# The last product of an attention-and-MLP kernel by one level of Strassen's scheme

### What does this kernel compute?

```python
xn = layernorm(x)                                   # x: 4 x 8192 x 2048
q, k, v = xn @ Wq.T, xn @ Wk.T, xn @ Wv.T
attn = (q * cumsum(k * v, axis=seq) * denom) @ Wo.T
hidden = sigmoid(xn @ quant(w1).T) * (xn @ quant(w2).T)    # 5632 wide
out = x + attn + hidden @ quant(w3).T               # quant: to -1, 0, 1
```

### What was edited?

One level of Strassen's scheme replaces the last product. A group's two halves of rows, and the two halves of the 60 chunks, make four quarters of activations, `11`, `12`, `21`, `22`. Seven products M1 to M7 of 30 chunks replace eight. A pass covers a group and 512 of 1,024 columns of either half of the output (`NF` = 2), so there are 8 passes. A product has 10 units of 3 chunks, and a unit is 12 matmuls. Seven combinations of weights per pair of chunks are made by VectorE while the MLP's chunks are made, and stored. Five of the seven products need a sum of two quarters of activations; VectorE makes it a unit at a time into a ring of four buffers (`Ar`). Each product is added from PSUM to one or two of the output's quarters, which are kept as float32 in `Yr`, and `x` is loaded into `Yr` ahead. ScalarE's queue issues the loads of `x` besides the stores. Weights come in units of 3 chunks into a ring of 12. Line breaks and lines that matter less are cut:

```diff
-FQ = 4
+KH = KC // 2
...
+def pair_tiles(i):
+    return [("wo", i), ("wo", i + NWO)] if i < NWO else [("w3", i - NWO), ("w3", i - NWO + HC // 2)]
...
+PRODUCTS = [
+    ("M3", ("11", None, None), (("12", ALU.add), ("22", ALU.add))),
+    ("M5", ("11", "12", ALU.add), (("12", ALU.add), ("11", ALU.subtract))),
+    ("M1", ("11", "22", ALU.add), (("22", ALU.add), ("11", ALU.add))),
+    ("M6", ("21", "11", ALU.subtract), (("22", ALU.add),)),
+    ("M2", ("21", "22", ALU.add), (("22", ALU.subtract), ("21", ALU.add))),
+    ("M4", ("22", None, None), (("21", ALU.add), ("11", ALU.add))),
+    ("M7", ("12", "22", ALU.subtract), (("11", ALU.add),)),
+]
...
+NG = 4
+NF = 2
+UN = KH // 3
+SUMMED = [i for i in range(NPR) if PRODUCTS[i][1][1]]
...
+FINAL = [(1, "12"), (4, "22"), (5, "21"), (6, "11")]
+ACC0 = {"12": 0, "22": 4, "21": 0, "11": 8}
+NEXT_X = {"12": ("21", 0), "22": ("22", 1), "21": ("12", 1), "11": ("11", 1)}
+FIRST = {("M3", "12"), ("M3", "22"), ("M5", "11"), ("M2", "21")}
...
-    s_w = nc.dram_tensor("s_w", [FQ, 128, KC * 512], BF16, kind="Internal").ap()
+    s_w = nc.dram_tensor("s_w", [NF, NPR, 128, KH * 512], BF16, kind="Internal").ap()
...
+        wab = page(1, 2)
+        wa, wb = page(1), page(2)
+        ws3, ws4 = SR[:, 4 * D:4 * D + 1024], SR[:, 4 * D + 1024:5 * D]
+        ws67 = page(6)
+        ws1 = SR[:, 7 * D:7 * D + 1024]
...
+        Wr = [SR[:, 8 * D + i * 1536:8 * D + (i + 1) * 1536] for i in range(10)] + [
+            SR[:, 3 * D + i * 1536:3 * D + (i + 1) * 1536] for i in range(2)]
+        Ar = [SR[:, D:D + 1536], SR[:, D + 1536:D + 3072], SR[:, 5 * D:5 * D + 1536],
+              SR[:, 6 * D:6 * D + 1536]]
+        Yr = ([BR[:, i * 1024:(i + 1) * 1024].bitcast(F32) for i in range(6)]
+              + [XB[:, 30 * D + i * 1024:30 * D + (i + 1) * 1024].bitcast(F32) for i in range(4)]
+              + [SR[:, i * 1024:(i + 1) * 1024].bitcast(F32) for i in range(2)])
...
+        def unit(g, fp, i, j):
+            return ((g * NF + fp) * NPR + i) * UN + j
+        def sum_index(g, fp, i, j):
+            return ((g * NF + fp) * len(SUMMED) + SUMMED.index(i)) * UN + j
+        def added(g, fp, i, sub=0, k=0):
+            done = (g * NF + fp) * 4 * sum(len(x[2]) for x in PRODUCTS)
+            return done + 4 * sum(len(x[2]) for x in PRODUCTS[:i]) + sub * len(PRODUCTS[i][2]) + k
+        def raw(qd, c, n):
+            o = (int(qd[0]) - 1) * KC + (int(qd[1]) - 1) * KH + c
+            return XB[:, o * 512:(o + n) * 512]
...
+            q.wait_ge(comb_st, 16 * NPR * KH)
...
-                if n >= 16:
-                    m = n - 16
-                    q.wait_ge(d_pe, d_index(m // (KU * FQ), m // KU % FQ, 1, m % KU))
-                elif n == 13:
-                    h_stored(q, NP + NU)
-                q.dma_start(out=Wr[n % 16], in_=s_w[fq, :, k * D:(k + 1) * D]
-                            ).then_inc(wl[n % 16], 16)
...
+            def h_load(g, qd, k):
+                half, c = int(qd[0]) - 1, (int(qd[1]) - 1) * KH + 6 * k
...
+                    i = {"11": 3, "21": 4, "12": 6, "22": 6}[qd]
+                    q.wait_ge(a_sum, sum_index(g - 1, NF - 1, i, 2 * k + 1) + 1)
+                    if qd == "11":
+                        q.wait_ge(wu_pe, unit(g - 1, NF - 1, 0, 2 * k + 1) + 1)
+                    if qd == "22":
+                        q.wait_ge(wu_pe, unit(g - 1, NF - 1, 5, 2 * k + 1) + 1)
+                q.dma_start(out=raw(qd, 6 * k, 6),
+                            in_=hs[2 * g + half, :, c * 512:(c + 6) * 512]).then_inc(hl[qd][k], 16)
...
+            h_after = {}
+            for g in range(NG - 1):
+                last = unit(g, NF - 1, 0, 0) + 12
+                for k in range(5):
+                    for qd, at in (("11", 40 + 4 * k), ("12", 62 + 2 * k), ("22", 64 + 3 * k),
+                                   ("21", 78 + 3 * k)):
+                        h_after.setdefault(last + at, []).append((g + 1, qd, k))
...
+            for n in range(12):
+                w_load(n)
+            for qd in ("11", "12", "21", "22"):
+                for k in range(5):
+                    h_load(0, qd, k)
+            for n in range(12, NG * NF * NPR * UN):
+                w_load(n)
+                for x in h_after.get(n, []):
+                    h_load(*x)
...
+            for g in range(NG):
+                for fp in range(NF):
+                    for i, (_, (qa, qb, _), _) in enumerate(PRODUCTS):
+                        p = (g * NF + fp) * NPR + i
+                        half = p % 2
+                        if p < 2:
+                            t.wait_ge(sg_d, NU - 2 + 2 * p)
+                            t.wait_ge(h_d, NP + NU - 2 + 2 * p)
+                        for j in range(UN):
+                            n = unit(g, fp, i, j)
+                            t.wait_ge(wl[n % 12], 16 * (n // 12 + 1))
+                            if qb:
+                                m = sum_index(g, fp, i, j)
+                                t.wait_ge(a_sum, m + 1)
+                                a = Ar[m % 4]
+                            else:
+                                if fp == 0 and j % 2 == 0:
+                                    t.wait_ge(hl[qa][j // 2], 16 * (g + 1))
+                                a = raw(qa, 3 * j, 3)
+                            for c in range(3):
                                 for sub in range(4):
+                                    if j == 0 and c == 0 and p >= 2:
+                                        t.wait_ge(y_d, added(0, (p - 2) // NPR, (p - 2) % NPR, sub + 1))
+                                    mm = t.matmul(bank(half * 4 + sub),
+                                                  a[:, c * 512 + sub * 128:c * 512 + (sub + 1) * 128],
+                                                  Wr[n % 12][:, c * 512:(c + 1) * 512],
+                                                  start=(j == 0 and c == 0),
+                                                  stop=(j == UN - 1 and c == 2))
+                                    if j == UN - 1 and c == 2 and sub < 3:
+                                        mm.then_inc(m_pe, 1)
+                            mm.then_inc(wu_pe, 1)
...
+            def wo_sums(i, tb):
+                fa, fb = Fr[F_POS[("wo", i)] % 4], Fr[F_POS[("wo", i + NWO)] % 4]
+                if tb == 5:
+                    f_wait(v, ("wo", i))
+                    f_wait(v, ("wo", i + NWO))
+                    v.tensor_copy(wa[:, 0:1024], fa[:, 0:1024])
+                    v.tensor_copy(wb[:, 1024:2048], fb[:, 1024:2048])
+                    v.tensor_tensor(ws3, fa[:, 1024:2048], fb[:, 1024:2048], ALU.subtract)
+                elif tb == 6:
+                    v.tensor_tensor(ws4, fb[:, 0:1024], fa[:, 0:1024], ALU.subtract)
+                    v.tensor_tensor(ws67[:, 0:1024], fa[:, 0:1024], fa[:, 1024:2048], ALU.add)
+                elif tb == 7:
+                    v.tensor_tensor(ws67[:, 1024:2048], fb[:, 0:1024], fb[:, 1024:2048], ALU.add)
+                    v.tensor_tensor(ws1, fa[:, 0:1024], fb[:, 1024:2048], ALU.add).then_inc(comb_d, 1)
+            def w3_sums(i, tb):
+                if tb == 5:
+                    quantise("w3", i - NWO, 2, wa, raw_d)
+                elif tb == 6:
+                    quantise("w3", i - NWO + HC // 2, 2, wb, raw_d)
+                elif tb == 7:
+                    both = wab.rearrange("p (a s w) -> p a s w", a=2, s=2)
+                    v.tensor_tensor(ws67.rearrange("p (a w) -> p a w", a=2), both[:, :, 0, :],
+                                    both[:, :, 1, :], ALU.add)
+                    v.tensor_tensor(ws3, wa[:, 1024:2048], wb[:, 1024:2048], ALU.subtract)
+                    v.tensor_tensor(ws4, wb[:, 0:1024], wa[:, 0:1024], ALU.subtract)
+                    v.tensor_tensor(ws1, wa[:, 0:1024], wb[:, 1024:2048], ALU.add).then_inc(comb_d, 1)
...
+                    for i in PAIR_AT[hc]:
+                        if tb == 5:
...
+                            v.wait_ge(comb_st, 16 * NPR * i)
+                        if i < NWO:
+                            wo_sums(i, tb)
+                        else:
+                            w3_sums(i, tb)
...
+            def build(g, fp, i, j):
+                _, (qa, qb, op), _ = PRODUCTS[i]
+                m = sum_index(g, fp, i, j)
+                if fp == 0 and j % 2 == 0:
+                    v.wait_ge(hl[qa][j // 2], 16 * (g + 1))
+                    v.wait_ge(hl[qb][j // 2], 16 * (g + 1))
+                if m >= 4:
+                    r = m - 4
+                    v.wait_ge(wu_pe, unit(0, r // UN // len(SUMMED), SUMMED[r // UN % len(SUMMED)],
+                                          r % UN) + 1)
+                v.tensor_tensor(Ar[m % 4], raw(qa, 3 * j, 3), raw(qb, 3 * j, 3), op).then_inc(a_sum, 1)
...
+            def add(g, fp, i, sub, k):
+                name, _, targets = PRODUCTS[i]
+                p = (g * NF + fp) * NPR + i
+                qd, op = targets[k]
+                y = ACC0[qd] + sub
```

(214 more changed lines are left out.)

2 lines of the change are left out of this document (removed).

### What did one profiled run look like?

How to read it: one execution, slowest core, us unless ns; L and a number is a source line. 1 busy time by engine, 2 the same in 40 slices (tenths; PEclk the granted TensorE clock), 3 DMA queues, 4 the chain that set the end, 5 groups by cost and what they waited for, 6 DMA issues and landing times.

```text
span 6022.9 us, 69827 instructions; the slowest of 8 cores (6015.6 to 6022.9 us)
## 1 busy us (share of the span) xinstructions
PE 5935.0 (99%) x28030; PEld 2712.9 (45%) x28030; DVE 1706.3 (28%) x2015; ACT 732.3 (12%) x888; POOL 337.2 (6%) x544
## 2 busy tenths in 40 slices
PE   5999999999999999999999999999999999999999
PEld 1454444444444444444444444444444444444444
DVE  6034555555553332223222322322100000000000
ACT  5034522122221000000000000000000000000000
POOL 0000000000000111111111111110000000000000
PEclk8999999999999999999999999999999999999999
DMA  7056465556651332222222222221534644645632
GB/s 245 1 175 204 165 208 195 197 195 212 202 202 63 117 114 83 86 86 85 85 84 93 82 86 86 93 83 58 169 104 138 206 128 141 193 125 165 181 95 81
DMA packets 181902, 799.42 MB, mean 133 GB/s; under 512 B 25424, under 2 KB 25424, under 8 KB 127312
## 3 DMA queue, kind: packets, MB, share of 16 engines
q1 hardware_dynamic: 131472, 666.99, 34.9%
q0 software_dynamic: 31680, 94.41, 4.1%
q10 hardware_dynamic: 18432, 33.56, 1.9%
HBM read 666.93 MB, written 127.93 MB: 132 GB/s over the span
## 4 chain that ended last, share of the span: by engine, by line
PE 97%; DMA 1%; DVE 1%; ACT 0%; issue 0%; DVEq 0%; SPq 0%; ACTq 0%
PE PS L462 62%; PE PS L517 28%; PE PS L453 4%; PE PS L428 3%; DMA SR<-xprev 1%; DVE stats L535 1%; PE PS L413 0%; ACT XB L697 0%; PE PS L440 0%; DVE SR L571 0%; DVE mv L541 0%; ACT BR L711 0%; DVE SR L566 0%; ACT rstd L691 0%; DVE BR L679 0%
## 5 line engine op out<-in xcount | busy, mean ns | idle before, releaser
L462 PE MATMUL PS<-XB,BR 128*128 128x512 bf16 x11520 | 2518.0, 379 | 1.6 <-DVE SR L636 1.3
L462 PEld LDWEIGHTS PS<-XB,BR 128*128 128x128 bf16 x11520 | 1126.6, 98 | 1358.8 <-issue 2.2
L517 PE MATMUL PS<-SR,XB 128*128 128x512 bf16 x7680 | 1657.8, 379 | 1.3 <-DVE SR L657 1.3
L462 PE MATMUL PS<-XB,SR 128*128 128x512 bf16 x5888 | 1302.0, 379 | 0.0
L517 PEld LDWEIGHTS PS<-SR,XB 128*128 128x128 bf16 x7680 | 751.4, 98 | 907.7 <-issue 1.8
L462 PEld LDWEIGHTS PS<-XB,SR 128*128 128x128 bf16 x5888 | 576.0, 98 | 692.9
L657 DVE TENSOR_TENSOR SR<-PS,SR 128x512 bf16<-128x512 f32 x352 | 243.5, 692 | 1711.7 <-PE PS L462 1711.7
L679 DVE TENSOR_TENSOR BR<-PS,BR 128x512 f32<-128x512 f32 x128 | 79.4, 682 | 1580.7 <-PE PS L517 1580.7
L789 POOL DMA_DIRECT2D hs<-SR x480 | 291.4, 607 | 3885.1 <-DVE SR L657 2038.0
L775 ACT ACTIVATE SR<-PS 128x512 bf16<-128x512 f32 x352 | 210.2, 597 | 2213.4 <-PE PS L462 2213.4
L428 PE MATMUL PS<-XB 128*128 128x512 bf16 (+3 forms) x1280 | 259.3, 364 | 75.2 <-ACT XB L697 70.6
(11 more groups left out here) (46 smaller groups left out, 856.2 us busy)
## 6 DMA issues: line engine op xcount, KB each, us to landing
SR<-w_b SPq DMA_DIRECT2D x264, 1024.0 KB, 6.4
SR<-s_w SPq DMA_DIRECT2D x240, 512.0 KB, 3.9
hs<-SR POOLq DMA_DIRECT2D x480, 128.0 KB, 2.2
XB<-hs SPq DMA_DIRECT2D x120, 512.0 KB, 7.5
SR<-xprev SPq DMA_DIRECT2D x32, 1024.0 KB, 6.5
BR<-xin SPq DMA_DIRECT2D x128, 256.0 KB, 4.3
out<-BR ACTq DMA_DIRECT2D x128, 256.0 KB, 5.4
s_w<-SR POOLq DMA_DIRECT2D x60, 512.0 KB, 7.5
```

The costliest lines, as they stand in the source:

```text
L462: m = t.matmul(ps, w[:, d * 128:(d + 1) * 128], XBt[:, 4 * tb:4 * tb + 4, d, :], start=(d == 0), stop=(d == 15))
L517: m = t.matmul(bank(half * 4 + sub), XB[:, h0:h0 + 128], Wr[n % 16][:, a * 512:(a + 1) * 512], start=(c == 0), stop=(c == KC - 1))
```

### How fast was the old version?

| what | before |
| --- | --- |
| time, median of 3 runs | 6141.43 us (6022.45 to 6275.91) |
| time of the profiled execution | 6024.44 us |
| span of its slowest core | 6022.9 us |
| TensorE busy in matmuls | 5935.0 us (99%) |
| VectorE busy | 1706.3 us (28%) |
| ScalarE busy | 732.3 us (12%) |
| bytes moved by DMA | 799.42 MB, mean 133 GB/s |
| load of one block of `s_w` | x240, 512.0 KB, 3.9 us to landing |
| load of one block of `hs` | x120, 512.0 KB, 7.5 us to landing |

### What happened to the run time?

Change in run time: -3.1%.

The changed kernel is faster: the ratio to the kernel before is 0.969, with a 95% interval of 0.9649 to 0.9732. Its two undisturbed executions took 5832.60 and 5839.88 us, against 6022.45 and 6022.93 us of the kernel before.

What follows compares the result with a forecast made beforehand. The prediction took TensorE as the bound: from the profiled 6,024 us, less 207 us of matmuls, plus 10 us for transfers and starts of passes, it got 5,827 us, and predicted 5,830 us, between 5,800 and 5,960.

Steps and rivals of the forecast that it cites:

- The sum of the forecast, 5,827 us: Whole kernel: the profiled 6,024 us, less 207, plus 10 for transfers and starts of passes.
- The matmuls, 207 us: Last product: 960 of 7,680 matmuls go, 0.216 us each, worth 207 us if TensorE still never waits.
- Transfers, 10 us: Loads of weights and reloads in the last product: few stalls expected, 10 us in all, with starts of passes.
- a queue that falls some 17 us behind in each of three reloads: DMA queue at reloads of activations: some 17 us behind each time, while the ring of 12 units covers about 28 us.
- its 217 GB/s for the reloads of two quarters: Reloads of quarters 12 and 22: 217 GB/s asked, beside 152 for weights and some 46 for x and stores.
- VectorE's sums of activations, 1.8 us each: Summed products: 50 sums of 128x1536 per pass, 1.8 us each, or less if two bf16 operands go faster.
- The way to a slower kernel that the prediction named: Summed products: builds of 3.6 us take 41 us of VectorE instead of 25.9, giving about 6,440 us; slower had chance 0.06.
- Sums of weights under the MLP's chunks, free: VectorE during the MLP's chunks: at most 6 us of sums in a unit of 6.9 us, so they hide.

### Why was the prediction right, and where a term was off?

It was forecast at 5,830 us, clearly faster: 6,024 us before, less 207 us of matmuls, plus 10 us for transfers. The undisturbed executions took 5832.60 and 5839.88 us, against 6022.45 and 6022.93 us before. The main cause is the count of matmuls: 960 of 7,680 go, each worth 0.216 us while TensorE never waits, 207 us in all. Two kinds of run show it. With an eighth product put back and all else of the change kept, the cores took 6014 to 6022 us, as with the kernel before. With seven products and hardly any wait, because the reloads of activations moved fewer bytes or were spread, they took 5807 to 5815 us.

The balance on core 5, in both traces: the span fell from 6019.7 to 5838.1 us, by 181.6 us. From first to last matmul the last product took 1657.4 us before, and 1450.2 us (on core 0) where the reloads moved a sixth of their bytes, so 207.2 us were to be had. The changed kernel took 1479.3 us on core 5 and gave 29.1 us back. The last product also began 3.4 us earlier. The sum of the forecast, 5,827 us, came out 12.9 us under the profiled execution, and 12.5 us of that are accounted for: 19.1 us too little for transfers on this core, less the 3.4 us of the earlier start and 3.2 us by which this core had been quicker than the slowest one before.

- **The matmuls, 207 us.** Right: 207.2 us.
- **Transfers, 10 us.** The place was right and the size was off: the slowest core gave 29.1 us back, with 21.8 us of waits for weights, and the fastest waited 0.8 us. The forecast was a queue that falls some 17 us behind in each of three reloads of activations, and a ring of 12 units of weights that covers about 28 us. By these figures nothing would wait; the 10 us were an allowance. On the slowest core weights landed up to 35.0 us after issue, so the ring was outrun. The rate was about as reckoned: 272 to 285 GB/s moved between 4700 and 4741 us with the DMA engines full. The demand was reckoned too low: its 217 GB/s for the reloads of two quarters is what ten loads make when spread evenly over 14 units, with 415 GB/s in all, but eight of the ten stand in the first nine units, 23.3 us, which is 270 GB/s and some 470 GB/s in all. The engines were also well filled when the burst began (share 0.85 over the 60 us before). How much either adds, no run separates; that spreading the same reloads took the waits to 2.5 us at most shows that the burst is what costs. The Trainium skill's page "DMA: Bandwidth & Descriptors", section "Specifications", gives about 358 GB/s of HBM for a core; the full engines stayed under it around the first reload, at 272 to 329 GB/s from 4700 to 4761 us.
- **The clock behind the waits.** Not in the forecast. The 29.1 us that core 5 gave back are 21.8 us of waits and 7.3 us more. After a wait of 6.27 us the granted clock was 0.50, 1.2 GHz, in the next 3.5 us, in which 9 matmuls ran where 16 fit at 0.216 us each. The 444 matmuls behind each of the three long waits (6.27, 5.50 and 7.99 us) took 98.37, 97.38 and 98.75 us, and the same 444 took 95.99 us on core 3, which hardly waited: that makes 6.5 of the 7.3 us.
- **VectorE's sums of activations, 1.8 us each.** This estimate was wrong, on the safe side: 956 ns. It was drawn through operations with float32 operands, and the type matters: a sum of 1,024 elements in SBUF took 683 ns from bf16 and 1215 ns from float32. A summed product's ten sums and eight adds are then 10 x 0.956 + 8 x 0.680 = 15.0 us of its 25.9 us, not 23.5 us, and on core 5 no wait of TensorE was for them. The Trainium skill's page "VectorE: DVE Perf Modes", section "The perf-mode tier table (the rule you actually need)", lists the bf16 form of this operation in SBUF at twice the rate, 1224 ns for 2,048 elements; the trace agrees, with 1215 ns for a sum of weights of that size. The way to a slower kernel that the prediction named, sums of 3.6 us that TensorE would wait for, was far off.
- **Sums of weights under the MLP's chunks, free.** Right. Core 5 between 2000 and 4300 us, first the kernel before, then the changed one (busy times of PE, PEld, VectorE, ScalarE and GpSimd with counts, granted clock, DMA share, GB/s):

```profile
2000.00:4300.00 2300.00, 2300.00 (x10658) 1042.75 (x10657) 673.54 (x583) 199.13 (x333) 241.46 (x375) 1.00 0.26 87
```

```profile
2000.00:4300.00 2300.00, 2300.00 (x10658) 1042.72 (x10657) 793.10 (x724) 198.86 (x333) 356.17 (x537) 1.00 0.31 108
```

TensorE (the first busy time) is busy for all 2,300 us in both, while VectorE (the third) does 120 us more, GpSimd (the last) 115 us more, and the bytes grow from 87 to 108 GB/s.

### What carries over to other kernels?

Where TensorE is busy without a gap, each matmul left out is worth its full time. The work that went to VectorE instead was free here, for it fitted into each stretch of TensorE's work, 15.0 of 25.9 us. But weights that serve fewer rows per load have to be loaded more often (560 loads of 384 KB instead of 240 of 512 KB), so reckon the demand on the DMA engines over the worst 25 to 50 us and not over the mean. The mean over the last product was 225 GB/s on core 5, and TensorE waited only where a burst of reloads came on top; spreading the same reloads took the kernel from 5832.60 and 5839.88 us to 5816.55 and 5817.38 us.

### What did the runs show of the hardware?

- A sum of two bf16 tiles in SBUF took VectorE 683 ns for 1,024 elements, 956 ns for 1,536 and 1215 ns for 2,048. From float32 tiles in SBUF 1,024 elements took 1215 ns, and 512 float32 elements with one operand in PSUM took 680 ns.
- The granted clock of TensorE was 0.50 of full speed in the 3.5 us behind an idle 6.27 us that followed one of 1.64 us. A single idle of 2.1 us on core 6 was enough for a mean of 0.66 over the next 5 us. On core 5 this made the waits a third dearer than they look (7.3 us on 21.8 us).
- With the DMA engines full (share 0.98), issuing a load of weights itself took up to 8.22 us instead of 0.32 us; with reloads of a sixth of the bytes it was 1.9 us at most on core 0.
- The eight cores of one execution, with the same program and sizes, saw weights land at most 28.7 to 35.0 us after issue, and their spans differed by 30.5 us (5807.6 to 5838.1 us).
